# Small reads of the first weights and of x's second half ahead of the vectors

## The diff under test

Two small transfers go ahead of the vectors on ScalarE's queue. Each reads 16 of 128 rows, every eighth, and 8 floats of each, one from w0 (first half of its columns), one from x's second half, into a scratch tile that nothing reads. Nothing waits for them.

```diff
+TOUCH = 8
...
+        touched = sb("touched", [P // TOUCH, 2, TOUCH])
...
-        stored = sem("stored")
+        stored, touch_loaded = sem("stored"), sem("touch_loaded")
...
+            act.dma_start(touched[:, 0, :], w0_kv[0:P:TOUCH, 0, 0:TOUCH]).then_inc(touch_loaded, 16)
+            act.dma_start(touched[:, 1, :], x[1, 0:P:TOUCH, 0:TOUCH]).then_inc(touch_loaded, 16)
             act.dma_start(vecs[:, :, :], vectors).then_inc(vecs_loaded, 16)
```

## What the kernel has to compute

```python
def block0(x):                        # linear attention, 8 heads of 32
    xn = group_norm(x, 32 groups)     # statistics of x, then scale and shift by channel
    q, k, v = split(qkv_w @ xn)
    att = einsum("hdn,hen->hde", softmax(k, over n), v)
    return x + proj_w @ einsum("hde,hdn->hen", att, q) + proj_b

def block1(y):
    q, k, v = split(w_qkv @ group_norm(y, 8 groups))
    c = einsum("hdn,hen->hde", softmax(k, over d), v)
    o = w_out @ einsum("hde,hdn->hen", c, softmax(q, over n)) + b_out
    return y + group_norm(o, 8 groups)
```

## Where the time went without the edit

| what | before |
|---|---|
| time, median of 3 runs | 80.21 us (80.1 to 83.83) |
| the profiled execution's own time | 80.57 us |
| span of its slowest core (core 1) | 78.8 us |
| spans of the other cores | 76.5 to 78.0 us |
| TensorE busy | 63.9 us (81%) |
| DMA issue to landing, x chunks | 5.9 us median, 2.8 to 7.0 |
| DMA issue to landing, w0 halves | 7.0 us median |
| DMA issue to landing, vectors | 3.0 us |

### One profiled run, no edit

How to read it: one execution, slowest core, us unless ns; L and a number is a source line. 1 busy time by engine, 2 the same in 40 slices (tenths; PEclk the granted TensorE clock), 3 DMA queues, 4 the chain that set the end, 5 groups by cost and what they waited for, 6 DMA issues and landing times.

```text
span 78.8 us, 1626 instructions; the slowest of 8 cores (76.5 to 78.8 us)
## 1 busy us (share of the span) xinstructions
PE 63.9 (81%) x650; PEld 54.1 (69%) x650; DVE 46.9 (60%) x124; ACT 31.6 (40%) x59; POOL 23.3 (30%) x37
## 2 busy tenths in 40 slices
PE   0861999999999977999999999999999889951000
PEld 0851977898799954889887898899995546741000
DVE  0116479145983312475589168699998962897910
ACT  3413081040597800264276024099975512005800
POOL 6360515071000493000116020007975430004600
PEclk9999999999999999999999999999999999998555
DMA  0969997000000000000000000000000000000374
GB/s 12 228 91 261 325 396 258 31 0 0 8 0 0 0 8 0 0 0 8 4 0 0 0 0 0 0 4 0 8 0 0 0 8 0 0 0 0 130 262 140
DMA packets 2167, 4.30 MB, mean 55 GB/s; under 512 B 368, under 2 KB 368, under 8 KB 2160
## 3 DMA queue, kind: packets, MB, share of 16 engines
q1 hardware_dynamic: 2016, 4.20, 17.9%
q10 hardware_dynamic: 144, 0.01, 0.1%
HBM read 3.15 MB, written 1.05 MB: 53 GB/s over the span
## 4 chain that ended last, share of the span: by engine, by line
PE 67%; DVE 12%; DMA 6%; ACT 4%; POOL 3%; issue 3%; SPq 0%; DVEq 0%; ACTq 0%
PE psum L456 15%; PE psum L235 9%; PE psum L398 8%; PE psum L282 8%; DMA xs<-x 6%; DVE gn_raw L552 4%; PE psum L346 4%; PE psum L353 3%; PE psum L372 3%; PE psum L432 2%; PE psum L445 2%; PE psum L310 2%; PE psum L477 2%; PE psum L228 1%; PE psum L437 1%
## 5 line engine op out<-in xcount | busy, mean ns | idle before, releaser
L944 POOL TENSOR_TENSOR gn_rstd<-gn_var,half_neg 128x1 f32<-128x1 f32 x6 | 3.7, 624 | 25.3 <-DVE gn_var L574 25.3
L456 PE MATMUL psum<-w_hi,yn_hi 128*128 128x256 f32 x32 | 9.4, 293 | 0.0
L456 PE MATMUL psum<-w_hi,yn_lo 128*128 128x256 f32 x32 | 9.0, 282 | 0.0
L456 PE MATMUL psum<-w_lo,yn_hi 128*128 128x256 f32 x32 | 9.0, 281 | 0.0
L552 DVE BATCH_NORM_STATS2 gn_raw<-psum 128x6 f32<-128x512 f32 x8 | 5.5, 690 | 1.9 <-PE psum L398 1.0
L456 PEld LDWEIGHTS psum<-w_hi,yn_hi 128*128 128x128 f32 x32 | 6.0, 188 | 0.2
L969 POOL TENSOR_TENSOR w_lo<-w,w_hi 128x768 fp32r<-128x768 f32 x2 | 3.6, 1818 | 8.5 <-ACT w_hi L840 8.5
L456 PEld LDWEIGHTS psum<-w_lo,yn_hi 128*128 128x128 f32 x32 | 6.1, 190 | 0.0
L552 DVE BATCH_NORM_STATS2 gn_raw<-xs 128x6 f32<-128x512 f32 x4 | 2.7, 689 | 5.7 <-DMA xs<-x 5.7
L456 PEld LDWEIGHTS psum<-w_hi,yn_lo 128*128 128x128 f32 x32 | 6.0, 187 | 0.0
L232 PE MATMUL psum<-avg_x 128*128 128x128 f32 x26 | 5.8, 398 | 0.0
(11 more groups left out here) (133 smaller groups left out, 170.3 us busy)
## 6 DMA issues: line engine op xcount, KB each, us to landing
xs<-x SPq DMA_DIRECT2D x4, 256.0 KB, 5.9
out<-result SPq DMA_DIRECT2D x4, 256.0 KB, 2.8
w<-w_qkv SPq DMA_DIRECT2D x1, 768.0 KB, 9.7
w<-w_kv SPq DMA_DIRECT2D x2, 256.0 KB, 7.0
w0q<-w_q SPq DMA_DIRECT2D x1, 256.0 KB, 8.3
p<-w_proj SPq DMA_DIRECT2D x1, 256.0 KB, 8.2
wo<-w_out SPq DMA_DIRECT2D x1, 256.0 KB, 9.7
vecs<-vectors ACTq DMA_DIRECT2D x1, 8.0 KB, 3.0
```

The source lines that it names most:

```text
L456: mm = pe.matmul(kv_bank(g, t), lhsT=y_part[:, c, tile(t)], rhs=w_part[:, c, g * KV:(g + 1) * KV], start=c == 0 and t % 2 == 0 and y_part ...
L944: pool.tensor_tensor(gn_rstd[:, s, c:c + 1], gn_var[:, s, c:c + 1], half_neg[:, :], ALU.pow).then_inc(gn_rstd_ready[s][c], 1)
```

## Expected

The prediction took the kernel to be bound by its first loads where the change acts. Of 1.8 us gained on the slowest core it counted 1.7 us: 80.2 - 1.7 = 78.5 us, range 77.6 to 80.4.

## On the chip

Run time went up by 3.3%.

The changed kernel took 82.29 us (median of 6 runs, 81.98 to 82.9) against 80.08 us before (6 runs), a ratio of 1.0328 with a 95% interval of 1.0274 to 1.0381. It is slower by 2.2 us, where a gain of 1.7 us was forecast.

What follows compares the result with a forecast made beforehand.

Steps and rivals of the forecast that it cites:

- the slack of the vectors: Ahead of the vectors on ScalarE's queue: two issues of about 0.4 us called cheap, vectors issued at 0.80, first read at 8.59 us.
- the cause of the gap: In x's loads, about 3.4 to 4.6 us: the stall was laid to first access of the first weights, overlappable by early reading.
- the gain of 1.8 us: On the slowest core: x's second chunk about 0.9 us after the first instead of 2.7, giving 1.8 us.
- A shift of the start: From the first useful matmul at 10.67 us: almost only TensorE follows, so an earlier start comes out at the end nearly whole.
- The rival named in the prediction: Ahead of x's first chunk: tiny reads stall the same 16 engines, moving the 1.2 us stall forward, 0.4 us extra; chance 0.10.

## Review

### Why the prediction was wrong

**The main cause.** The two small reads delay the issue of the vectors from 0.80 to 1.71 us, and at 1.71 us they stand beside the 256 KB load of the first half of the first weights (w0) and land with it: 6.4 to 7.6 us after their issue on the eight cores, where they took 2.9 to 3.2 us before. VectorE, which waits for them ahead of the group variance, then stands idle up to 3.21 us. With the vectors issued late, and w0's first half and all loads behind it held back until they were in, they took 3.8 to 4.8 us: the large loads beside them are what makes a late place slow. With the vectors issued at 1.7 us and no small read at all the kernel was already 1.4% and 2.0% slower in two measurements (81.64 and 81.68 us against 80.16 and 79.97); with the reads put behind the vectors it took 80.01 us against 79.97. The remaining 0.6 to 0.8 us comes with the reads standing ahead on the same queue: with both fetching from the vectors' own tensor the kernel took 82.4 us. In the traces the vectors' first packet moves 2.1 to 4.0 us after the issue behind two reads, and 1.6 to 2.0 us without any. The exact size of this part is open, since the intervals of the two kinds of run just touch.

**The step that failed: the slack of the vectors.** The prediction set the delay of two issues of 0.4 us against vectors "first read at 8.59 us" and called it cheap. That takes the landing time of 3.0 us as a property of the transfer. With it the 0.91 us of delay would have fitted: before the change the vectors had landed by 3.7 to 4.0 us, and the group variance began at 6.3 us at the earliest on any core. But the landing time depends on what is loaded beside the vectors: issued at 0.80 us beside x's first chunk the vectors took 2.9 to 3.2 us, at 1.24 us beside x's second chunk 3.4 to 4.9 us, at 1.7 us beside w0's first half 5.7 to 7.6 us. So the vectors land at 8.1 to 9.3 us in the changed kernel, and the slack is gone. The Trainium skill, DMA: Bandwidth & Descriptors, says under Issuing engines are not separate DMA queues that transfers started by different engines "will ultimately run on the same 16 DMA engines and interleave with each other, regardless of the engine that started them". The trace agrees: in the changed kernel the vectors and w0's first half, from two different queues, land within 0.2 us of each other on every core.

**The step before it failed too: the cause of the gap.** The prediction read a fall of the load rate to 0 to 31 GB/s as the first access of the first weights, which an early read would take out. (By its own row the fall lasts from 3.6 to 4.8 us, one slice later than the prediction has it.) After the change the slowest core still showed 0 GB/s from 4.4 to 4.8 us, and with w0 and all loads behind it not issued before 6.47 us one core still showed 0 GB/s from 4.0 to 5.4 us and x's second chunk at 6.30 us. Between 3.4 and 5.2 us the rate fell to 31 GB/s or less on six cores before the change and on four after it, in one execution each, but x's second chunk came no sooner: VectorE started on it between 4.2 and 6.4 us before, 5.0 as a mean over the cores, and between 4.6 and 6.4 after, 5.3 as a mean. So the gain of 1.8 us had nothing to come from. The kernel with both reads behind the vectors gave a ratio of 1.001, and so did the one with a read of w0 ahead of them at 0.80 us, as early as in the change. What makes the gap was not found.

**What held.** A shift of the start does come out at the end nearly whole. The first real matmul starts at 9.38 us before and 11.17 us after, as means over the cores, 1.79 us later; the mean span grows from 77.5 to 79.6 us and the time by 2.2 us.

Another 0.5 us lies in the first twelve real matmuls, which take 4.49 us before and 5.01 us after. They start 0.43 us apart and, from one of them on, 0.23 us. With 512 columns each that is 1.2 and 2.2 columns a ns, near the lower and the upper of TensorE's two clock levels, 1.2 and 2.4 GHz; the profile's granted clock reads 1.00 for the stretch in both traces. Before the change every core reached the quicker pace within the twelve, after it three cores, the slowest among them, did not. TensorE stood idle ahead of the twelve for 0.1 us as a mean before and 1.6 us after. In the four traces with late vectors this idle time is 1.5 to 1.9 us and the twelve take 4.8 to 5.0 us; in the three with early vectors it is 0.1 to 0.2 us and they take 4.1 to 4.5 us. That the idle time delays the quicker pace is likely by this but not shown, since one core of the changed kernel took 4.91 us after only 0.06 us of idle time.

**The rival named in the prediction** had the small reads take the engines' time ahead of x's first chunk, for 80.6 us. Something of this can be seen: on three cores after the change the rate dips to 0 to 73 GB/s between 2.2 and 3.0 us, and VectorE starts on the first chunk there at 4.0 to 4.8 us, against 3.5 to 3.8 us on all cores before. But it is not where the time went. With a read of w0 alone ahead of the vectors the first chunk was 0.3 us later too, as a mean, and the ratio was 1.001. The rival looked for the harm in the big loads; the harm was in the small one.

### What to carry to other kernels

A small transfer that something waits for belongs ahead of the large loads of all queues, not only at the front of its own: here 0.4 us of delay was free and 0.9 us cost 1.5 to 2.2 us. Its landing time has to be read together with what is issued beside it, and the slack it seems to have is worth nothing once it falls in with a large load. Before a gap in the loads is put down to what comes next, hold back what comes next and see whether the gap stays.

### What the runs showed of the hardware

- 8 KB of vectors in 128 pieces, with the same issue of about 0.4 us, took 2.9 to 3.2 us to land when issued at 0.80 us, 3.4 to 4.9 us at 1.24 us, and 5.7 to 8.5 us at 1.7 us, the longest behind two small reads. With the large loads behind x's first half held back the same late issue took 3.8 to 4.8 us.
- Two reads of 0.5 KB ahead on the same queue held back the first packet of the vectors: it moved 2.1 to 4.0 us after the issue, and 1.6 to 2.0 us with no read ahead.
- A load can stand at 0 GB/s for over 1 us with no other large load issued, and its last few packets come afterwards. This differs from core to core in one execution: VectorE started on x's second chunk at 4.2 us on one core and at 6.4 us on another.
- Reading 16 rows of a tensor ahead did not shorten the load of that tensor: w0's first half took 3.8 to 6.7 us on the eight cores before, and 6.2 to 7.4 us after.
